# Two attentions in one program: the second one's input in three pieces, half of its projections moved into the first four chunks, and a second PSUM area for the tail of the first

### What does this kernel compute?

```python
x = x + _L0_conv_ref(_gn(x), ...)   # first attention: 3x3 patches matched, softmax over 576, 6x6 patches folded, 3x3 conv
x = x + _L1_conv_ref(_gn(x), ...)   # second attention: plain, 2304 x 2304

def _L1_conv_ref(x, Wq, bq, Wk, bk, Wv, bv):
    q = _conv1x1(x, Wq, bq).reshape(b, c, n)
    k = _conv1x1(x, Wk, bk).reshape(b, c, n)
    v = _conv1x1(x, Wv, bv).reshape(b, c, n)
    scores = jnp.einsum('bci,bcj->bij', q, k)
    attn = jax.nn.softmax(scores, axis=-1)
    out = jnp.einsum('bcj,bij->bci', v, attn)
```

### Which lines change?

Six things. (1) For tiles from number 31 on, transposes and patch sums alternate between two PSUM areas, freed by the end of the scores, and so does the folding of batch 1's rows; behind the last scores PE takes transposes, patch sums and folding in the opposite order, and GpSimd makes both row sums of the last three tiles. (2) g1 and its split are made in three pieces of 768 pixels. (3) Projections go in the order PROJ. Only the first 12 (batch 0) are made ahead of the first chunk, eight with their low part on DVE and four by subtraction. (4) The 20 units start when three projections are done, and the other projections and the values stand between them; chunk 0's units go by key range first. (5) Batch 1's 12 projections are made in chunks 0 to 3, three in each, all in PSUM bank 3. (6) Bank 3 therefore serves the units only from number 80 on; until then they have two banks.

```diff
+DRAIN = NT - 5
+PROJ = [(0, 0, 0), (0, 0, 1), (0, 1, 0), (0, 0, 2), (0, 0, 3), (0, 0, 4), (0, 0, 5)] \
+    + [(0, 1, c) for c in range(1, NCH)] + [(1, w, c) for w in range(2) for c in range(NCH)]
+LOW_ON_DVE, IN_LEAD = 8, 12
+AFTER_UNIT = {0: "p4", 1: "v6 v7 v8 v9 v10 v11", 2: "p5", 3: "p6 v12 v13 v14 v15", 5: "p7", 6: "v16 v17", 7: "p8",
+              8: "s8 p9", 9: "s9", 10: "p10", 11: "s10", 12: "p11", 13: "s11"}
+UNIT_NEEDS = [2, 3, 4, 6, 6]
+CHUNK_NEEDS = [2, 7, 8, 9, 10, 11, 18, 19, 20, 21, 22, 23]
+THIRD_BANK_FROM = UNITS * 5 + UNITS_AHEAD
+PIECE = N // 3
...
             for step in range(NT + FINAL_LAG + 1):
...
+                if step < NT:
+                    fold_tile(step)
+                    patch_sums(step - PV_LAG)
+                    transposes(step - TR_LAG)
+                else:
+                    transposes(step - TR_LAG)
+                    patch_sums(step - PV_LAG)
+                    fold_tile(step)
...
             def project(m):
 
-                b, which, c = m // (2 * NCH), m // NCH % 2, m % NCH
-                if m >= 4:
-                    pe.wait_ge(S["proj_done"], m - 3)
-                if m in (0, NCH // 2):
-                    pe.wait_ge(S["g1_low"], 1 + (m > 0))
+                b, which, c = PROJ[m]
+                if m > IN_LEAD:
+                    projected(m - 1)
+                elif m >= 4:
+                    projected(m - 4)
+                pe.wait_ge(S["g1_low"], c // 2 + 1)
...
             pe.wait_ge(S["negi"], 1)
-            for m in range(2 * NCH):
+            for m in range(4):
                 project(m)
-            for j in range(16):
+            for j in range(6):
                 values(j)
...
                 b, c = divmod(n, NCH)
-                t, u = divmod(i, 5)
+                t, u = unit_place(n, i)
                 k = 15 * n + i
-                if k == UNITS + UNITS_AHEAD:
-                    pe.wait_ge(S["proj_done"], 2 * NCH * B)
+                if n == 0 and i % IT == 0:
+                    projected(UNIT_NEEDS[u])
+                if n and i == 0:
+                    projected(CHUNK_NEEDS[n])
+                if k == THIRD_BANK_FROM:
+                    projected(2 * NCH * B - 1)
...
-            for n in range(-1, NCH * B + 1):
+            todo = {"p": project, "s": subtract_high, "v": values}
+            for k in range(UNITS + UNITS_AHEAD):
+                max_scores(*divmod(k, UNITS))
+                for what in AFTER_UNIT.get(k, "").split():
+                    todo[what[0]](int(what[1:]))
+
+            for n in range(NCH * B + 1):
                 for s in range(STEPS):
                     units = [divmod(u, UNITS) for u in unit_range(n, s)]
-                    first = units[:-3] if n < 0 or len(units) > 3 else []
+                    first = units[:-3] if len(units) > 3 else []
                     for unit in first:
                         max_scores(*unit)
-                    if n < 0:
-                        for m in second_projections(s):
-                            project(m)
-                    if 0 <= n < NCH * B:
+                    if s % 2 and n < 4:
+                        subtract_high(IN_LEAD + 3 * n + s // 2)
+                    if n < NCH * B:
                         for f in range(GROUP):
                             scores(n, GROUP * s + f)
+                    if s % 2 == 0 and n < 4:
+                        project(IN_LEAD + 3 * n + s // 2)
                     for unit in units[len(first):]:
                         max_scores(*unit)
...
                     A(ex[:, k % EX], ps[:, 4 + k % 3, 0:CH], ACT.Exp).then_inc(S["s_exp"], 1)
+                    if n < 4 and j % (2 * GROUP) == GROUP - 1:
+                        project(IN_LEAD + 3 * n + j // (2 * GROUP))
+                    if n < 4 and j % (2 * GROUP) == GROUP:
+                        low_part(IN_LEAD + 3 * n + j // (2 * GROUP))
...
-            V.tensor_scalar(g1[:], x1[:], mv[:, 0:1], rstd, ALU.subtract, ALU.mult).then_inc(S["g1_ready"], 1)
-            dve.wait_ge(S["g1_ready"], 1)
-            for f in range(2):
-                r = slice(N // 2 * f, N // 2 * f + N // 2)
+            def g_piece(f):
+                r = slice(PIECE * f, PIECE * f + PIECE)
+                V.tensor_scalar(g1[:, r], x1[:, r], mv[:, 0:1], rstd, ALU.subtract, ALU.mult).then_inc(S["g1_ready"], 1)
+
+            def g_piece_low(f):
+                r = slice(PIECE * f, PIECE * f + PIECE)
+                dve.wait_ge(S["g1_ready"], f + 1)
                 dve.wait_ge(S["g1_high"], f + 1)
                 V.tensor_tensor(gst1[B * C:P, r], g1[:, r], gst1[0:B * C, r].bitcast(F32), ALU.subtract)\
                     .then_inc(S["g1_low"], 1)
...
-            for m in range(2 * NCH):
-                low_part(m)
...
+            for m in range(3):
+                low_part(m)
+            for k in range(UNITS + UNITS_AHEAD):
+                chunk_max(*divmod(k, UNITS))
+                for m in {2: [3], 5: [4], 8: [5, 6], 11: [7]}.get(k, []):
+                    low_part(m)
+                if k == UNITS - 1:
+                    max_parts(0)
...
+def unit_place(n, i):
+
+    return (i % IT, i // IT) if n == 0 else divmod(i, 5)
...
+def proj_bank(m):
+
+    return 3 + m % 4 if m < IN_LEAD else 3
 
 
 def unit_bank(k):
 
-    return k % 2 if k < UNITS + UNITS_AHEAD else (0, 1, 3)[k % 3]
+    return k % 2 if k < THIRD_BANK_FROM else (0, 1, 3)[k % 3]
...
+def tr_bank(r):
+
+    return 0 if r >= DRAIN and r % 2 else 4
+
+
+def pv_bank(r):
+
+    return 2 if r >= DRAIN and r % 2 == 0 else 6
+
+
+def fin_bank(n):
+
+    return 3 if n > HL and n % 2 else 7
...
 def rows_on_pool(r):
 
-    return False
+    return r >= NT - 3
```

More of the change, by code:

```diff
@@ L566, in _, with fold_tile @@
                       4: lambda: embedding(1, 1), 7: lambda: fold(1)}
+            def fold_tile(step):
+                n = final_row(step - FINAL_LAG)
+                if n is not None:
+                    b, c = n // HL, FINAL_ORDER[n % HL]
+                    pe.wait_ge(S["pv_copied"], min(step - FINAL_LAG + 1, QT * (b + 1)))
+                    if n == HL:
+                        pe.wait_ge(S["exp_done"], NT)
+                    if n > HL:
+                        pe.wait_ge(S["x1_ready"], n - 1)
+                    elif n:
+                        pe.wait_ge(S["x1_ready"], n)
+                    mm(ps[C * b:C * b + C, fin_bank(n), 0:ROW], wt("sel"), xs[:, c:c + 6 * HH - 5:6, 0:W],
+                       start=True, stop=True).then_inc(S["fin_mm"], 1)
@@ new lines, in patch_sums @@
+            def patch_sums(r):
+                if 0 <= r < NT:
+                    pe.wait_ge(S["col_sum"], r + 1)
+                    if r > DRAIN:
+                        pe.wait_ge(S["exp_done"], NT)
+                        pe.wait_ge(S["pv_copied"], r - 1)
+                    elif r:
+                        pe.wait_ge(S["pv_copied"], r)
+                    else:
+                        pe.wait_ge(S["g_copied"], B)
+                    b, t = r // QT, r % QT // HL
+                    w0, w1 = columns(t)
+                    for k in range(BL):
+                        last = mm(ps[:, pv_bank(r), 0:HH * (w1 - w0)], gt[b][:, k], yb[:, r % 2, k, :, 0:w1 - w0],
+                                  start=(k == 0), stop=(k == BL - 1))
+                    last.then_inc(S["pv_mm"], 1)
@@ new lines, in transposes @@
+            def transposes(r):
+                if 0 <= r < NT:
+                    pe.wait_ge(S["row_sum"], r + 1)
+                    if r >= DRAIN:
+                        pe.wait_ge(S["exp_done"], NT)
+                        pe.wait_ge(S["tr_copied"], r - 1)
+                        pe.wait_ge(S["col_part"], r - 1)
+                    elif r:
+                        pe.wait_ge(S["tr_copied"], r)
+                        pe.wait_ge(S["col_part"], r)
+                    else:
+                        pe.wait_ge(S["wn_ready"], B)
+                    for k in range(7):
+                        last = nc.tensor.transpose(ps[0:KT, tr_bank(r) + k // 4, P * (k % 4):P * (k % 4) + P],
+                                                   rsum[:, r % RS, k:k + 5 * KT - 4:5], wt("ident"))
+                    last.then_inc(S["tr_mm"], 1)
@@ L645, in _, with projected @@
             pe.wait_ge(S["tr_copied"], NT)
-            def project(m):
-                b, which, c = m // (2 * NCH), m // NCH % 2, m % NCH
-                if m >= 4:
-                    pe.wait_ge(S["proj_done"], m - 3)
-                if m in (0, NCH // 2):
-                    pe.wait_ge(S["g1_low"], 1 + (m > 0))
+            def projected(m):
+                if m < LOW_ON_DVE:
+                    pe.wait_ge(S["proj_done"], m + 1)
+                else:
+                    pe.wait_ge(S["rest_done"], m - LOW_ON_DVE + 1)
+            def project(m):
+                b, which, c = PROJ[m]
[4 more added lines that the diff above has]
+                pe.wait_ge(S["g1_low"], c // 2 + 1)
                 for part in range(2):
```

(98 more changed lines are left out.)

22 lines of the change are left out of this document (8 added, 14 removed).

### What does the profiler show before the change?

One profiled execution on the slowest core, in us unless ns is written; L12 is line 12 of the kernel. 1 busy time (PEld: TensorE's weight loads), 2 busy tenths in 40 slices (PEclk: granted clock), 3 DMA queues, 4 the chain that ended last, 5 costly groups with the idle time before them and its releaser, 6 DMA issues.

```text
span 415.7 us, 7082 instructions
## 1 busy us (share of the span) xinstructions
PE 373.9 (90%) x2408; PEld 283.4 (68%) x2408; DVE 300.4 (72%) x547; ACT 258.6 (62%) x594; POOL 250.0 (60%) x245
## 2 busy tenths in 40 slices
PE   4799997798999999777898879999999999999985
PEld 4787986798987899764565666666666566656542
DVE  5659349988898888888575348778777877777622
ACT  2565566888878789864363666566556555655661
POOL 4162466757675557644300029898889889988951
PEclk9999998999999999999895568999999999999999
DMA  5003410361010101000000000000000000000000
GB/s 141 0 2 39 77 50 1 83 82 50 2 51 2 50 2 51 3 0 0 2 0 0 0 2 1 3 5 7 5 3 5 7 8 0 7 6 7 4 4 9
DMA packets 6899, 7.97 MB, mean 19 GB/s; under 512 B 4240, under 2 KB 4880, under 8 KB 6704
## 3 DMA queue, kind: packets, MB, share of 16 engines
q1 hardware_dynamic: 6720, 7.39, 8.8%
q10 hardware_dynamic: 144, 0.14, 0.1%
HBM read 1.47 MB, written 0.59 MB: 5 GB/s over the span
## 4 chain that ended last, share of the span: by engine, by line
PE 60%; DVE 16%; ACT 8%; POOL 7%; issue 5%; DMA 2%; SPq 0%; DVEq 0%; ACTq 0%; POOLq 0%
PE ps L694 12%; PE ps L742 11%; PE ps L725 10%; PE ps L630 4%; PE ps L592 4%; POOL rsum L437 3%; PE ps L617 3%; POOL prob L412 3%; ACT yt L900 3%; PE ps L654 3%; PE ps L604 2%; DVE yb L1128 2%; DVE small L1219 2%; DVE small L1151 2%; PE ps L703 2%
## 5 line engine op out<-in xcount | busy, mean ns | idle before, releaser
L1219 DVE TENSOR_REDUCE small<-ps 128x1 f32<-128x512 f32 (+1 forms) x180 | 106.1, 632 | 45.7 <-PE ps L694 43.4
L977 ACT ACTIVATE ex<-ps 128x384 f32<-128x384 f32 x216 | 91.5, 493 | 68.1 <-PE ps L725 68.0
L456 POOL TENSOR_TENSOR es<-ex 128x384 f32<-128x384 f32 x69 | 69.4, 1006 | 57.2 <-ACT ex L977 41.3
L694 PE MATMUL ps<-kst,qst 96*128 96x512 f32 (+1 forms) x180 | 71.3, 461 | 2.1 <-DVE small L1219 2.1
L459 POOL TENSOR_TENSOR es<-es,ex 128x384 f32<-128x384 f32 x69 | 69.4, 1006 | 5.4
L437 POOL TENSOR_TENSOR rsum<-rsum,prob 128x576 f32<-128x576 f32 x36 | 50.3, 1397 | 35.6 <-DVE rsum L1173 35.6
L694 PEld LDWEIGHTS ps<-kst,qst 96*128 96x128 f32 x180 | 44.8, 263 | 26.1 <-DVE small L1219 25.0
L725 PE MATMUL ps<-qst,kst 98*128 98x384 f32 x216 | 56.8, 367 | 4.3 <-DMA qst<-small 2.4
L742 PE MATMUL ps<-ex,vst 128*32 128x384 f32 x432 | 53.7, 492 | 0.8 <-issue 0.8
L744 PE MATMUL ps<-es,wts 128*32 128x384 f32 x144 | 53.2, 492 | 0.0
L617 PEld LDWEIGHTS ps<-yb,gt 120*128 120x128 f32 x360 | 43.8, 191 | 8.5 <-issue 7.9
(11 more groups left out here) (145 smaller groups left out, 569.2 us busy)
## 6 DMA issues: line engine op xcount, KB each, us to landing
prob<-prob SPq DMA_DIRECT2D x12, 252.0 KB, 2.8
mrest<-mst SPq DMA_DIRECT2D x6, 144.0 KB, 5.7
mst<-mst SPq DMA_DIRECT2D x4, 192.0 KB, 4.6
x<-in_x SPq DMA_DIRECT2D x2, 288.0 KB, 4.2
out<-res SPq DMA_DIRECT2D x12, 48.0 KB, 1.5
wts<-in_w SPq DMA_DIRECT2D x1, 512.0 KB, 5.4
wh<-wl SPq DMA_DIRECT2D x4, 108.0 KB, 3.3
qst<-small SPq DMA_DIRECT2D x24, 1.5 KB, 2.0
```

Source lines behind the costliest of these rows:

```text
L456: own(nc.gpsimd.tensor_tensor(v, ex[:, k % EX], ex[:, (k + 1) % EX], ALU.add))
L694: mm(ps[:, unit_bank(k), 0:MAXU[u][1]], qst[b][0:96, CH * c + t:CH * (c + 1) + t - 2:IT], kst[b][0:96, MAXU[u][0]:MAXU[u][0] + MAXU[u][1]] ...
L977: A(ex[:, k % EX], ps[:, 4 + k % 3, 0:CH], ACT.Exp).then_inc(S["s_exp"], 1)
L1219: V.reduce_max(mx[:, n % 2, t, u:u + 1], ps[:, unit_bank(k), 0:MAXU[u][1]], AX.X).then_inc(S["a_max"], 1)
```

### How fast was the old version?

| | |
|---|---|
| median (three runs) | 416.92 us (414.35 to 417.55) |
| profiled execution: time, span | 417.47 us, 415.7 us |
| PE, DVE busy | 373.9 us (90%), 300.4 us (72%) |
| ACT, POOL busy | 258.6 us (62%), 250.0 us (60%) |
| mean granted clock of TensorE | 0.955 |

### Faster or slower?

The kernel now needs 4.0% more time.

The kernel after took 433.47 us (median of four runs, 431.69 to 434.16) against 417.22 us before in the same comparison: ratio 1.040, interval 1.034 to 1.046. It is slower, on the other side of the forecast.

A forecast was written before the change was run, and what follows sets the result against it. It took dependency waits to bound the kernel around the change and PE to be the limit from the first scores on. From 416.9 us it took 18 us off ahead of them and added 12 in the loop: 411 us, range 404 to 417.

The forecast's parts named there:

- 18 us ahead of the loop: Before the first exponential's scores at 245.18: tail, pieces of g1 and shorter lead together remove 18 us.
- The tail of the first attention: End of first attention: double areas let the last tiles overlap, leaving one pass down the chain; about 4 us less.
- The three pieces of g1: Start of second attention: making the normalised input in thirds starts the projections about 2 us earlier.
- The lead from first projection to first scores: Half the projections, VectorE and PE about 19 us each, imperfect overlap: 36.8 us becomes 22 to 23, counted as 12 less.
- The loop: First four chunks, PE full: projections 7 us and two banks 5 us, with small corrections, give back 12 us.
- the missing bank in each pair of steps: First four chunks: the last of each four units waits for a maximum, about 0.45 us twelve times, 5 us.
- each projection with its subtraction: First four chunks: twelve projections of two matmuls and a subtraction, about 0.6 us each, 7 us.
- 1 us off for chunk 0: Chunk 0 of the loop: it waited for maxima already, so it hides perhaps 1 us of the added cost.
- 1 us on for the clock: Chunk loop: part of the half-clock stretch may now fall into the full PE loop, 1 us more.
- The way to the other side: First chunk: half clock covers its 12 us of PE work, two banks stall PE longer; 422 us; slower had chance 0.12.

### Why was the prediction wrong?

The prediction was 411 us, 6 us less than before. The kernel took 433.47 us, 1.040 times the 417.22 us of before.

**Main cause.** The change moves batch 1's twelve projections into the first four chunks of the second attention, where TensorE has no idle time (40.00 of 40.00 us busy before), and takes the third PSUM bank of the maximum units (the matmuls that find the row maxima) for them. The loop of the chunks grew by 17.0 us (170.5 to 187.5), and all that lies ahead of it became only 0.3 us shorter (245.18 to 244.87). Without these projections and with the third bank back the changed kernel took 416.33 us, ratio 1.001 to the 415.70 us of the kernel before in that comparison. With the projections away but still two banks it took 423.82 us, so the bank is worth 7.5 us. Two banks put into the kernel before, with nothing else changed, cost 7.7 us (423.37 us, ratio 1.017, interval 1.011 to 1.023). The projections are the rest, 8.1 us when each kernel is held against the kernel before in its own comparison (433.47 against 417.22, 423.82 against 415.70).

**Where the forecast failed.** It took off 18 us ahead of the loop and put 12 us on in it; the traces show 0.3 and 17.0 us. Most of the miss of 22.5 us is therefore ahead of the loop, in two steps: the tail, which had the wrong sign, and the overlap of the engines between the first projection and the first scores, which was not there. The cost in the loop was too small by 5 us.

**The tail of the first attention: forecast 4 us less, measured 5.2 us more (the step with the wrong sign).** The forecast was that double areas let the last tiles overlap, so that one pass down a tile's chain is left behind the last row sum. It did not look at the order of work on each engine. Behind the last scores PE now takes transposes first. For tile 30 it waits 4.19 us there on VectorE's column sum; ScalarE waits 6.16 us for the patch sums behind, and ScalarE's last normalisation slips from 176.16 to 181.35 us. The tail put alone into the kernel before cost 4.6 us (420.33 us); the same tail with PE in the order of before took 416.56 us, no difference from before (ratio 1.001, interval 0.998 to 1.004). So PE's new order costs 3.8 us. A second order was changed too: VectorE takes the first row sum ahead of the column sums there. With PE in its old order that row sum still took 1.85 us beside GpSimd (0.75 us before) and the column sum behind it started 2.06 us later, about what g1, the normalised input of the second attention, was late (2.0 us). This is read from the trace; no run takes it back by itself.

The double areas did not bring their gain either. With PE's old order the patch sums of the last tiles still start 3.38 us apart (194.85 and 198.23 us), for the folding stands between them in PE's program and waits for ScalarE's copy. With the new order VectorE's column sums of the last tiles start 2.9 us apart, and one step of VectorE is just as long:

```profile
196.80 0.82 DVE L1176 TENSOR_TENSOR yb<-ps,yt 120x640 f32<-120x640 f32 x1
...
197.54 0.22 DVE L1186 TENSOR_TENSOR yb<-yt 120x40 f32<-120x40 f32 x1
197.68 0.82 DVE L1190 TENSOR_TENSOR yb<-yb,yt 120x640 f32<-120x640 f32 x1
...
198.53 0.55 DVE L1237 SCALAR_TENSOR_TENSOR x<-ps,x 32x384 f32<-32x384 f32 x1
...
199.11 0.55 DVE L1242 BATCH_NORM_STATS2 small<-x 64x6 f32<-64x384 f32 x1
199.70 0.82 DVE L1176 TENSOR_TENSOR yb<-ps,yt 120x640 f32<-120x640 f32 x1
```

There VectorE is the next full engine: 3.38 us for a tile became 2.9 us, not the length of PE's 1.4 us.

**The three pieces of g1: forecast 2 us, measured 2.0 us, but the units' input came no sooner.** The first projection starts 3.16 us behind g1 in place of 5.11. The first maximum unit, however, waits for a low part on VectorE, and VectorE makes that only after all three pieces: 6.52 us behind g1 (215.06 - 208.54), where the kernel before had its first at 6.32 us (209.62 - 203.30). VectorE's subtractions for the three pieces took 4.61 us, for the two of before 3.47 us; GpSimd's pass over x1 ran beside them and took 3.73 us, 2.19 us before.

**The lead from first projection to first scores: forecast 12 us less, measured 3.6 us less (the step that failed most).** The forecast took some 19 us of work for VectorE and as much for PE, let the two overlap, and came to 22 to 23 us. (Against the 36.8 us of before that is 14 us and not 12; the sum counted the 2 us of the pieces inside it, although these are gained ahead of the first projection.) The stretch took 33.17 us. PE's work in it was too small in the forecast: it was busy 26.30 us. And the two engines overlapped too little. In the chain of waits over these 33 us about 18 us lie on PE and 13 us on VectorE, one behind the other, nearly all at half clock:

```profile
221.16 0.60 PE ps L735
221.78 0.69 DVE small L1277
222.51 0.62 DVE kst L1270
223.17 0.80 PE ps L735
223.97 0.64 PE ps L695 x2
```

A unit, its maximum, a low part that the next key range needs, the next unit, and then a projection in PE's way. Twelve projections and some subtractions fewer made PE busy for 5.9 us less (32.19 to 26.30), and 3.6 us of that came out as time. The clock took a part: its mean between first projection and first scores was 0.67 before and 0.57 after. With the tail as before, the lead from g1 to first scores gained 7.6 us (41.9 to 34.3 us; 5.6 us with the change's tail), still short of the 14 us for pieces and lead together.

**The loop: forecast 12 us more, measured 17.0 us more.** The mechanism was right and the terms too small. At full clock a chunk grew from 13.67 to 17.41 us, 3.74 us or 15.0 us in four chunks: 0.56 us for the missing bank in each pair of steps (forecast 0.45) and 0.69 us for each projection with its subtraction (forecast 0.6). The forecast then took 1 us off for chunk 0, which waited for maxima before, and put 1 us on for the clock. Half clock lay over 6.8 us of the loop before and over some 16 us after (first scores 244.87, back at full clock at about 260.4). With the tail of before and the same second attention, the half clock ended at 242 us, 4 us into the loop, and the stretch from the first scores to the first matmuls that take up a chunk's sums took 26.4 us in place of 29.45 us for the same code. So about 3 us of the 17.0 are the longer half clock; an estimate from two traces, as no run changes the clock alone. That kernel took 425.53 us, 6.4 us less than the kernel after when each is held against the kernel before in its own comparison; the tail alone explains 4.6.

**The way to the other side** that the forecast named, half clock over the whole first chunk together with longer bank stalls, did happen in the main (245 to 260 us at 0.50). It was priced at 422 us, with some 12 us for the half clock; the half clock cost about 3 us, and what was missing in the price was the tail's loss and the failed gain of the lead.

**Open.** Why TensorE stayed at half clock until 260.4 us after the change. With the tail of before it was back by 242 us; with the change's tail and lead but no projections in the loop it was back at 248.9 us (three banks) and 252.3 us (two banks), so the tail alone does not settle it. The stretch 245 to 260 us has PE busy 14.29 of 15.00 us at half clock after the change and 13.15 of 15.00 us at full clock with the tail of before, so the busy share does not tell the two apart. Also open is how much of the tail's loss is VectorE's new order and how much GpSimd's row sums, beside which VectorE's column sums took 2.04 us in place of 0.82.

### What carries over to other kernels?

Work that is moved from a latency-bound lead into a loop where the same engine is full costs its whole time there, and frees in the lead only what was on the chain; count also the buffer that it needs in the loop, which here was worth as much as 0.56 us in each pair of steps. When two engines work in turn, a stretch is the sum of their parts along the chain and not the larger of their totals; here 18 us on one and 13 us on the other made most of 33. A drain behind the last tile is checked engine by engine in program order: an engine that takes a later tile's work first can hold back the very operation, here a normalisation, that starts the remaining tiles. When a buffer is doubled, look at what one step of each engine takes; the next fullest engine sets the new period.

### What did the runs show of the hardware?

VectorE and GpSimd hold each other up. In the timeline after the change, 166 to 209 us, the same VectorE sum of two SBUF tiles (L1190) takes 2.03 us beside GpSimd's row sum and 0.82 us when GpSimd is idle (the row at 197.68 above):

```profile
185.01 1.41 POOL L441 TENSOR_TENSOR rsum<-prob 128x576 f32<-128x576 f32 x1
185.07 2.03 DVE L1190 TENSOR_TENSOR yb<-yb,yt 120x640 f32<-120x640 f32 x1
186.50 1.78 POOL L447 TENSOR_TENSOR rsum<-rsum,prob 128x576 f32<-128x576 f32 x1
187.02 0.81 DVE L1176 TENSOR_TENSOR yb<-ps,yt 120x640 f32<-120x640 f32 x1
```

GpSimd's second row sum takes 1.78 us in place of 1.31. L1176, which starts while GpSimd is still in L447 and reads one operand from PSUM, keeps its 0.81 us. The Trainium skill, "SBUF — State Buffer", section "Who interferes with whom", says that a VectorE instruction with two SBUF inputs contends with a GpSimd instruction that reads SBUF, and one with at most one SBUF input, outside the two-port modes, does not; the trace agrees in both halves, with 2.03 and 0.81 us.

TensorE's granted clock has two levels here, 2.4 and 1.2 GHz. After the change PE was idle for 2.37 us before 216.90, and the clock fell to 0.50 in the microsecond before that; in the kernel before it fell at about 217.8 us while PE worked without a gap at matmuls of 64 columns, came back at 241.7, and fell again in the microsecond behind 244 to 245 us, in which PE was idle. After the change it stayed low for 44 us (about 216.0 to 260.4), with PE busy 20.29 of 25.00 and 14.29 of 15.00 us. The Trainium skill, "TensorE: Matmul & The Clock Gate", section "Part 1: The HAM clock gate (the "warmup" mystery)", says that activity releases the throttle; here 14.29 of 15.00 us of busy time did not, so PE's busy time in the profile is not enough to forecast the return of the clock.
